# A graph layer on one core: first filter product of 28 chunks from bf16 parts, and transposed sums handed over in halves

## Chip, core and metric

The kernel runs on one core of a Trainium2 chip. The metric is the device time of one execution in microseconds (us). The engines are TensorE (PE, its weight loads PEld), VectorE (DVE), ScalarE (ACT), GpSimd (POOL) and SyncE (SP), which issues most DMAs.

## What is computed

```python
h   = relu(layernorm(x))                          # x: 100000 x 128 f32
Wij = ssp(edge_attr @ W_f1 + b_f1) @ W_f2 + b_f2  # 25000 edges, edge_attr: 25000 x 20
Wij = Wij * edge_weight[:, None]                  # ssp(t) = softplus(t) - ln 2
agg = segment_sum((h @ W_in2f)[dst] * Wij, src, 100000)
out = x + ssp(agg @ W_o1 + b_o1) @ W_o2 + b_o2
```

The edges come sorted by `dst`; `src` is random.

## The kernel before

The work has three stages.

**Preparation** (to about 97 us). The 25000 edges make 49 chunks of 512 (`CHUNKS`, four tiles of 128 each, `TPC`). The chunks from 21 (`NATURAL`) on, 28 of them, are the moved chunks: their edges are put in another order by one-hot products on PE, so that the low rows of `agg` are complete early. For that their f32 features are cut into three bf16 parts (20 features x 3 parts = 60 rows, then 9 rows of indices and weights, 80 in all with filling) and stored in DRAM as `paid`. Meanwhile POOL gathers the rows of `x`, one indirect DMA per tile, 196 in all (L549), and SP clears `agg` in DRAM.

**The chunk loop** (about 97 to 498 us). Each step `n` works on one chunk, on all engines, in an order written out by hand, with a single buffer for each intermediate. PE (`step`): `sum_pairs(n-1)` (L754), `transpose_h(n)` (L740), `sum_rows(n-1)` (L765, waits for `sumT_sb`), `sum_onward` (L777), `in2f` (L728), `filter_2` (L725, L728), `spread_last` (L783, waits for DVE's `last_sb`), then the first filter product of the next chunk: `filter_1(n+1)` with four f32 products (L715) for the natural chunks, `filter_1_rows(n+1)` with one f32 product over 97 rows (L721) for the moved ones. ACT (`step`): logarithm (L612), `evac_sumT(n-1)` (L616, PSUM to SBUF), `evac_hT` (L620), for moved chunks `cast_feats(n+1)` (L589: the 80 bf16 rows widened to f32 into `feat_rows`), `evac_sum` (L631), `evac_g` (L626), `exp_1(n+1)` (L608, waits for `a1_ps`), `centre(n+1)` (four of L638). DVE (`step`): statistics of chunks of the next group (`lead`, L973; in steps 0 to 2 of a group of seven eight instructions), `act1` (L1076), `find_pairs` (L1023 to L1032), `messages` (L1059, waits for `w_ps`), `find_onward` (L1040 to L1052). At the border between groups DVE goes round a loop.

The sums of a chunk go from `rows_io` into `agg` by four indirect adding DMAs (scatters) that POOL issues (L563), 196 in all, after the last gather. A scatter waits until the one three tiles before (`DISTANCE`), from chunk 28 (`FAR_FROM`) on four tiles before, has landed.

SP brings for each moved chunk `load_feats` (L429): 80 rows of `paid`, in runs of 128 bf16 (256 bytes), into one of four buffers (`FBUFS`), when ACT has read the buffer's last contents.

**The node stage** (about 498 us to the end). 98 blocks of 1024 nodes: SP loads a block of `agg` (L460) into one of seven slots in `edge_sb`, which the chunk loop uses until its end; PE transposes and multiplies (L869, L728, with a bias product L725), ACT and DVE apply `ssp` (L686, L691, L1231), DVE adds `x` (L1241), SP stores the block (L484). Blocks of `x` are loaded ahead (L446) into whatever is free, among that pieces of `rows_io` whose sums have been scattered. SP's order between the loops is: 14 loads of `x` into pairs of chunks of `rows_io`, pair `p` after chunk `2p+1` has been scattered; a wait for the end of the chunk loop (L475); the loads `x_ahead`, which are five into `work_sb` and then one for pair 14; then the first loads of `agg`:

```python
            def load_x_after(m, pair, spent):
                if pair is not None:
                    sp.wait_ge(sum_ps, 2 * pair + 3)
                    for j in range(TPC):
                        sp.wait_ge(scattered[j], 16 * (2 * pair + 2))
                ...
                load_x(m)

            for m in range(XEARLY, XEARLY + XFIRST):
                load_x_after(m, m - XEARLY, None)
            sp.wait_ge(fT_sb, CHUNKS)
            sp.wait_ge(onward_sb, CHUNKS)
            sp.wait_ge(sum_ps, CHUNKS)
            for load in x_ahead:
                load_x_after(*load)
```

Of the kernel before, what the change touches and what calls it, by code (L numbers as in the profile page):

```python
# [13 lines left out]
P = 128  # L14
NODES = 100000
EDGES = 25000
D = 128
# [42 lines left out]
FBUFS = 4  # L60
FLIGHTS = 20
# [63 lines left out]
def gnn_layer(nc, x, src, dst, edge_attr, edge_weight, w_in2f, w_f1, b_f1, w_f2, b_f2, w_o1, b_o1, w_o2, b_o2, out):  # L125
# [4 lines left out]
    with ExitStack() as ctx:  # L130
# [85 lines left out]
        feat_in_rows = [edge_sb[0:PAY, k * CHUNK // 2 + NATURAL * TPC * RBF :][:, 0 : CHUNK // 2].bitcast(BF16) for k in range(FBUFS)]  # L216
# [21 lines left out]
        w1_parts = sb("w1_parts", [ONE + 1, D])  # L238
        feat_rows = sb("feat_rows", [ONE + 1, CHUNK])
# [64 lines left out]
        cols_set = sem("cols_set")  # L304
        feat_in_dma = [sem(f"feat_in_dma{k}") for k in range(FBUFS)]
# [62 lines left out]
        def _(sp):  # L368
# [104 lines left out]
            sp.wait_ge(fT_sb, CHUNKS)  # L473
# [104 lines left out]
        def _(act):  # L578
# [62 lines left out]
            def step(n, first=False, ahead=2):  # L641
# [4 lines left out]
                if ahead == 3:  # L646
                    cast_feats(n + 1)
                elif ahead >= 1:
                    evac_featT(n + 1)
                if ahead == 2:  # L650
# [4 lines left out]
                if ahead >= 1:  # L655
# [16 lines left out]
            step(0, first=True)  # L672
            with act.Fori(1, NATURAL - 2) as n:
                step(n)
            step(NATURAL - 2, ahead=1)
# [598 lines left out]
```

## Time and profile before

| | us |
|---|---|
| Median of 3 runs | 885.27 (884.85 to 886.47) |
| Profiled execution | 886.41 |
| Its span | 884.3 |

| Engine | busy us | share |
|---|---|---|
| PE | 723.9 | 82% |
| PEld | 624.7 | 71% |
| DVE | 635.3 | 72% |
| ACT | 532.4 | 60% |
| POOL | 603.1 | 68% |

The profile lists for each engine what it ran, for how long, and what ended its idle time. A chain of waits follows the last instruction back to what released it. The DMA share is the mean busy share of the core's 16 DMA engines; the queue of SP (SPq) is read in its own rows. Shares are averages over three stages with different limits, so that each stage is read by itself.

### The profile page before, as it was taken

The page shows a single profiled execution, that of the slowest core. Times are in us where ns is not written, and L with a number is a line of the kernel's source. Part 1 is how long each engine was busy: PE and PEld are TensorE (multiplying, and loading weights), DVE is VectorE, ACT ScalarE, POOL GpSimd, SP SyncE. Part 2 cuts the span into 40 slices and gives each one's busy share as a digit, 9 for nine tenths or more (in the row PEclk, how much of TensorE's full clock was granted, in tenths as well). Part 3 has the DMA queues.
Part 4 walks back from the last instruction along what each step waited for, and adds up shares of the span by engine and source line. Part 5 has one row for each costly group of instructions (what it writes and reads, how often), then busy time and mean ns, then how long its engine had stood idle before and what let it go on. Part 6 is the DMA issues. An engine that isn't in the chain of part 4 may idle for free.

```text
span 884.3 us, 17079 instructions
## 1 busy us (share of the span) xinstructions
PE 723.9 (82%) x5190; PEld 624.7 (71%) x5190; DVE 635.3 (72%) x2048; ACT 532.4 (60%) x988; POOL 603.1 (68%) x450
## 2 busy tenths in 40 slices
PE   1475599999999999999999489729776899699885
PEld 1133578877877777777777379629775898599885
DVE  8897677778778787787666358418665588669785
ACT  2444366566666665656566167518665688579784
POOL 7877777777777778888867877777736354646530
PEclk9998799999999999999999889969999899989998
DMA  6799899997256666555595699999999999999998
GB/s 169 245 362 355 308 399 410 408 406 290 65 113 124 130 129 105 72 77 79 68 309 105 161 332 365 358 357 361 359 375 419 353 418 419 418 418 419 420 419 329
DMA packets 107651, 252.66 MB, mean 286 GB/s; under 512 B 23874, under 2 KB 54017, under 8 KB 101334
## 3 DMA queue, kind: packets, MB, share of 16 engines
q1 hardware_dynamic: 73110, 226.44, 67.4%
q0 software_dynamic: 34496, 25.72, 18.8%
q8 instruction: 16, 0.26, 0.1%
q14 instruction: 29, 0.24, 0.1%
HBM read 133.90 MB, written 118.20 MB: 285 GB/s over the span
## 4 chain that ended last, share of the span: by engine, by line
PE 48%; DMA 22%; ACT 16%; DVE 7%; issue 3%; SPq 3%; ACTq 1%; DVEq 0%
PE bank L728 18%; DMA edge_sb<-agg 16%; PE bank L765 6%; PE bank L869 6%; ACT work_sb L638 5%; PE bank L777 5%; DVE rows_io L1158 3%; ACT work_sb L612 3%; PE bank L721 3%; PE ps_mask L728 3%; ACT work_sb L616 3%; ACT work_sb L608 2%; PE bank L725 2%; PE bank L715 2%; DMA out_dram<-rows_io 2%
## 5 line engine op out<-in xcount | busy, mean ns | idle before, releaser
L563 POOL DMA_INDIRECT agg<-rows_io,agg_idx x196 | 304.6, 1554 | 90.0 <-issue 47.5
L549 POOL DMA_INDIRECT rows_io<-in_x_dram,dst_idx x196 | 191.5, 977 | 61.3 <-issue 59.4
L1231 DVE SCALAR_TENSOR_TENSOR act<-act,bank 128x512 f32<-128x512 f32 x196 | 134.7, 687 | 125.4 <-ACT act L691 122.2
L686 ACT ACTIVATE act<-bank,ln 128x512 f32<-128x512 f32 x196 | 134.8, 688 | 119.2 <-PE bank L869 117.0
L869 PE MATMUL bank<-ident,edge_sb 128*128 128x128 f32 x784 | 123.5, 283 | 74.3 <-DMA edge_sb<-agg 74.3
L728 PE MATMUL bank<-wo,act 128*128 128x128 f32 x1176 | 158.8, 279 | 0.2 <-DVE act L1231 0.2
L728 PEld LDWEIGHTS bank<-wo,act 128*128 128x128 f32 x1176 | 153.3, 196 | 3.9 <-issue 0.4
L869 PEld LDWEIGHTS bank<-ident,edge_sb 128*128 128x128 f32 x784 | 94.1, 146 | 80.4 <-DMA edge_sb<-agg 63.0
L691 ACT ACTIVATE act<-act,half 128x512 f32<-128x512 f32 x196 | 139.5, 712 | 0.0
L754 PE MATMUL bank<-work_sb 128*128 128x512 f32 (+3 forms) x392 | 113.9, 433 | 0.4 <-DVE work_sb L1059 0.4
L754 PEld LDWEIGHTS bank<-work_sb 128*128 128x128 f32 x392 | 72.9, 190 | 53.1 <-issue 19.9
L574 POOL TENSOR_TENSOR rows_io<-rows_io,bo_rows 128x1024 f32<-128x1024 f32 x29 | 68.6, 2366 | 57.2 <-DMA rows_io<-in_x_dram 56.8
L1059 DVE SCALAR_TENSOR_TENSOR work_sb<-bank,per_edge,work_sb 128x128 f32<-128x128 f32 x196 | 55.2, 344 | 67.5 <-PE bank L728 67.2
L1023 DVE SCALAR_TENSOR_TENSOR work_sb<-edge_sb,per_edge,ps_mask 128x512 f32<-128x512 int32 x196 | 95.3, 541 | 0.0
L608 ACT ACTIVATE work_sb<-bank,ln 128x512 f32<-128x512 f32 x49 | 33.7, 687 | 84.4 <-PE bank L721 42.5
L765 PE MATMUL bank<-wo,work_sb 128*128 128x128 f32 x392 | 56.8, 288 | 21.5 <-ACT work_sb L616 21.5
L765 PEld LDWEIGHTS bank<-wo,work_sb 128*128 128x128 f32 x392 | 47.4, 191 | 33.1 <-ACT work_sb L616 33.1
L638 ACT ACTIVATE work_sb<-rows_io,minus_mean 128x128 f32<-128x128 f32 (+1 forms) x196 | 62.0, 389 | 5.6 <-DVE per_edge L1011 5.6
L1241 DVE TENSOR_TENSOR rows_io<-bank,rows_io 128x512 f32<-128x512 f32 x93 | 63.5, 683 | 0.0
L631 ACT ACTIVATE rows_io<-bank 128x512 f32<-128x512 f32 (+1 forms) x49 | 29.3, 597 | 53.7 <-PE bank L777 53.7
L831 PE MATMUL bank<-rows_io 128*80 128x512 bf16 x112 | 30.8, 409 | 30.1 <-ACT rows_io L598 21.7
L777 PE MATMUL bank<-rows_io,work_sb 128*128 (+1 forms) x414 | 54.1, 275 | 0.0
(164 smaller groups left out, 1200.1 us busy)
## 6 DMA issues: line engine op xcount, KB each, us to landing
agg<-clear_sb SPq DMA_DIRECT2D x49, 1024.0 KB
edge_sb<-agg SPq DMA_DIRECT2D x98, 512.0 KB, 14.9
rows_io<-in_x_dram SPq DMA_DIRECT2D x62, 512.0 KB, 14.5
out_dram<-rows_io SPq DMA_DIRECT2D x61, 512.0 KB, 14.4
edge_sb<-src_padded SPq DMA_DIRECT2D x49, 256.0 KB, 4.4
clear_sb<-in_x_dram SPq DMA_DIRECT2D x21, 512.0 KB, 9.8
out_dram<-clear_sb SPq DMA_DIRECT2D x21, 512.0 KB, 14.3
work_sb<-in_x_dram SPq DMA_DIRECT2D x12, 512.0 KB, 8.0
```

The lines of the kernel that those rows point to most:

```text
L549: gp.indirect_dma_start(rows_io[:, t * D : (t + 1) * D], None, x[:, :], bass.IndirectOffsetOnAxis(dst_idx[:, t : t + 1], 0)).then_inc(gath ...
L563: gp.indirect_dma_start(agg[:, :], bass.IndirectOffsetOnAxis(agg_idx[:, t : t + 1], 0), rows_io[:, t * D : (t + 1) * D], None, compute_op= ...
L638: op = act.activation(h[:, j * P : (j + 1) * P], rows_io[:, tile_cols(t)], ACT.Relu, bias=minus_mean[:, bass.ds(t, 1)])
L686: act.activation(act2[u % RING][:, :], ps_z2[u % RING][:, :], ACT.Exp, bias=ln2[:, :]).then_inc(exp2, 1)
L691: act.activation(tile[:, :], tile[:, :], ACT.Ln, bias=half[:, :], scale=0.5).then_inc(log2, 1)
L728: mm = pe.matmul(tile, lhs[:, j * P : (j + 1) * P], w[:, :], start=parts is None, stop=True, skip_group_check=parts is not None)
L754: mm = pe.matmul(ps_sumT[:, j * P : CHUNK], msg[:, j * D : (j + 1) * D], pairs[j][:, :], start=j == 0, stop=True, skip_group_check=True,)
L765: mm = pe.matmul(ps_sum[:, j * D : (j + 1) * D], sumT[:, j * P : (j + 1) * P], wo1[:, :], start=j == 0, stop=True, skip_group_check=True,)
L777: mm = pe.matmul(ps_sum[:, to * D : (to + 1) * D], onward[i][:, to * P : (to + 1) * P], sent, start=False, stop=True, skip_group_check=True)
L869: tr = pe.transpose(ps_z2[u % RING][:, j * P : (j + 1) * P], agg_in_sb[slot][:, at : at + D], ident[:, :])
L1023: op = dve.scalar_tensor_tensor(pairs[j][:, :], src_all[:, c, j * P :], src_now[:, k : k + 1], ps_mask[:, 0 : CHUNK - j * P], ALU.is_equal ...
L1231: dve.scalar_tensor_tensor(act2[k][:, :], act2[k][:, :], LOG_CAP, ps_z2[k][:, :], ALU.min, ALU.max).then_inc(act2_sb, 1)
```

## The change

- For the moved chunks the bf16 rows go into PE as they are. `load_feats` brings the 60 feature rows twice, to partitions 0 to 59 and 64 to 123 (two DMAs, 120 rows of 256-byte runs for 80 before). `filter_1_rows` multiplies all 128 rows by `w1_high` (first part of the weights on the one copy, second part on the other, bias parts on three rows that are one) and adds a second product of 60 rows with the third part of the weights. `cast_feats` is gone from ACT.
- `load_feats` now waits for `a1_ps` (PE has read the buffer) where it waited for `fT_sb`; so does SP at the end of the chunk loop.
- `evac_sumT` evacuates two halves of 256 columns, each with its own increment; `sum_rows` waits for the first half, and before its third tile for the second.
- Preparation loses three DVE instructions (filling `feat_rows`, its bias row) and has seven small weight loads on SP for three. The weights are cut and packed by DVE in four pieces after steps 2 to 5 of the first group (21 instructions and a `nop`).
- ACT's loop over the moved chunks is a loop for what was written out; PE's two loops over them are written out.

```diff
@@ sync
-            sp.wait_ge(s_init, 10)
-            for k in range(3):
-                sp.dma_start(w1_parts[k * RBF : (k + 1) * RBF, :], w_f1[:, :]).then_inc(s_par, 16)
+            sp.wait_ge(s_init, 9)
+            for k in range(6):
+                at = k // 3 * SECOND + k % 3 * RBF
+                sp.dma_start(w1_copies[at : at + RBF, :], w_f1[:, :]).then_inc(s_copies, 16)
+            sp.dma_start(w1_copies[BIAS_AT : BIAS_AT + 3, :], b_f1.rearrange("(a d) -> a d", a=1).to_broadcast([3, D])).then_inc(s_copies, 16)
...
-                sp.wait_ge(fT_sb, max(NATURAL, n - FBUFS + 1))
-                sp.dma_start(
-                    feat_in_rows[n % FBUFS].rearrange("w (j c) -> w j c", c=P),
-                    paid[first : first + TPC, :, quarter * P : (quarter + 1) * P].rearrange("j w c -> w j c"),
-                ).then_inc(feat_in_dma[n % FBUFS], 16)
+                if n == NATURAL:
+                    sp.wait_ge(w1_set, 1)
+                elif n >= NATURAL + FBUFS:
+                    sp.wait_ge(a1_ps, n - FBUFS + 1)
+                for at in (0, SECOND):
+                    sp.dma_start(
+                        feat_in_rows[n % FBUFS][at : at + 3 * RBF, :].rearrange("w (j c) -> w j c", c=P),
+                        paid[first : first + TPC, 0 : 3 * RBF, quarter * P : (quarter + 1) * P].rearrange("j w c -> w j c"),
+                    ).then_inc(feat_in_dma[n % FBUFS], 16)
...
-            sp.wait_ge(fT_sb, CHUNKS)
+            sp.wait_ge(a1_ps, CHUNKS)
@@ scalar
-            def cast_feats(n):
-                act.wait_ge(feat_in_dma[n % FBUFS], 16 * ((n - NATURAL) // FBUFS + 1))
-                act.wait_ge(a1_ps, n)
-                act.activation(feat_rows[0:PAY, :], feat_in_rows[n % FBUFS], ACT.Copy).then_inc(fT_sb, 1)
...
-                act.activation(sumT[:, :], ps_sumT[:, :], ACT.Copy).then_inc(sumT_sb, 1)
+                for k in range(2):
+                    cols = slice(k * CHUNK // 2, (k + 1) * CHUNK // 2)
+                    act.activation(sumT[:, cols], ps_sumT[:, cols], ACT.Copy).then_inc(sumT_sb, 1)
@@ tensor
             def filter_1_rows(n):
+                if n == NATURAL:
+                    pe.wait_ge(w1_set, 2)
                 pe.wait_ge(act1_sb, n)
-                pe.wait_ge(fT_sb, n + 1)
-                pe.matmul(ps_a1[:, :], w1_parts[:, :], feat_rows[:, :], start=True, stop=True).then_inc(a1_ps, 1)
+                pe.wait_ge(feat_in_dma[n % FBUFS], 32 * ((n - NATURAL) // FBUFS + 1))
+                rows = feat_in_rows[n % FBUFS]
+                pe.matmul(ps_a1[:, :], w1_high[:, :], rows, start=True, stop=False)
+                pe.matmul(ps_a1[:, :], w1_cut[2][0 : 3 * RBF, :], rows[0 : 3 * RBF, :], start=False, stop=True).then_inc(a1_ps, 1)
...
-                pe.wait_ge(sumT_sb, n + 1)
...
+                    if j % 2 == 0:
+                        pe.wait_ge(sumT_sb, 2 * n + j // 2 + 1)
@@ vector
-            dve.memset(feat_rows[:, :], 0.0).then_inc(s_init, 1)
...
-                dve.memset(feat_rows[ONE : ONE + 1, :], 1.0).then_inc(s_init, 1)
...
-                dve.tensor_scalar(w1_parts[ONE : ONE + 1, :], b1_rows[ONE : ONE + 1, 0:D], -LN2, None, ALU.add).then_inc(s_init, 1)
...
+                elif c == 2:
+                    set_ones()
+                elif c == 3:
+                    select_rows()
+                elif c == 4:
+                    split_filter()
+                elif c == 5:
+                    pack_filter()
```

## Rows read from the trace of the kernel before

**Rows 1.** Windows: stretch, its us, busy us by engine, PE clock, DMA share, GB/s.
```profile
256.00:320.00 64.00, 60.50 (x383) 47.64 (x383) 51.13 (x237) 41.12 (x88) 47.45 (x32) 1.00 0.63 125
320.00:497.00 177.00, 167.21 (x1102) 135.03 (x1101) 130.70 (x589) 102.90 (x220) 140.67 (x91) 1.00 0.63 111
...
502.00:510.00 8.00, 0.00 (x0) 0.00 (x0) 0.00 (x0) 0.00 (x0) 6.16 (x5) 0.50 1.09 349
522.00:560.00 38.00, 35.57 (x296) 34.16 (x294) 29.52 (x46) 29.67 (x46) 28.89 (x19) 1.00 1.10 348
...
760.00:840.00 80.00, 67.52 (x578) 66.38 (x577) 61.62 (x96) 62.14 (x97) 44.97 (x19) 0.94 1.03 419
```

**Rows 2.** Chain that ended last, one late chunk: start us, us, what.
```profile
375.22 1.16 PE bank L765 x8
...
379.89 0.93 PE bank L721 x2
...
380.84 0.69 ACT work_sb L608
...
383.84 0.38 PE bank L765
```

**Rows 3.** Timeline of PE, same chunk: start, us, engine, line, operation.
```profile
378.45 0.38 PE L725 MATMUL bank<-b_parts,ones_bf 128*128 128x512 bf16 x1
...
379.72 1.08 PE L721 MATMUL bank<-feat_rows,w_parts 97*128 97x512 f32 x2
...
382.80 0.60 PE L740 MATMUL bank<-ident,work_sb 128*128 128x128 f32 x4
```

**Rows 4.** Groups by line, ACT's evacuations: busy us, mean ns, idle before.
```profile
L616 ACT ACTIVATE work_sb<-bank 128x512 f32<-128x512 f32 x49 | 28.3, 578 | 3.9 <-PE bank L754 3.9
...
L584 ACT ACTIVATE featT<-bank 80x128 f32<-80x128 f32 x21 | 5.7, 273 | 17.2 <-PE bank L708 17.2
```

**Rows 5.** Timeline of DVE: the messages of two steps, idle before them.
```profile
379.76 1.12 DVE L1059 SCALAR_TENSOR_TENSOR work_sb<-bank,per_edge,work_sb 128x128 f32<-128x128 f32 x4 [0.28 <-PE bank L728]
...
388.37 1.12 DVE L1059 SCALAR_TENSOR_TENSOR work_sb<-bank,per_edge,work_sb 128x128 f32<-128x128 f32 x4 [1.31 <-PE bank L728]
```

**Rows 6.** Timeline of SP's queue around the end of the chunk loop.
```profile
445.63 37.38 SPq L446 DMA_DIRECT2D rows_io<-in_x_dram  x14
498.00 2.34 SPq L446 DMA_DIRECT2D work_sb<-in_x_dram  x5
500.58 0.33 SPq L446 DMA_DIRECT2D rows_io<-in_x_dram  x1
501.93 1.54 SPq L460 DMA_DIRECT2D edge_sb<-agg  x3
```

**Rows 7.** Waits of SP's queue, 496 to 503 us: us in total, times, longest.
```profile
SPq L475 <- PE bank L777: 14.9, 1, 14.9
```

**Rows 8.** Waits of SP's queue, 0 to 105 us.
```profile
SPq L409 <- DVE clear_sb L960: 7.2, 1, 7.2
```

**Rows 9.** Timeline of POOL: the 13th scatter and the 120th, chunk 29's last.
```profile
281.15 1.55 POOL L563 DMA_INDIRECT agg<-rows_io,agg_idx  x1 [2.19 <-DMA agg<-rows_io,agg_idx]
...
494.09 1.55 POOL L563 DMA_INDIRECT agg<-rows_io,agg_idx  x1 [0.31 <-issue]
```

**Rows 10.** Line 563: all scatters; the landing time of the 119th and 120th.
```profile
L563 POOL DMA_INDIRECT agg<-rows_io,agg_idx x196: 1552/1553/1639, 256.9 to 649.7; - x196
...
DMA to landing us min/median/max: 3.3/3.3/3.3
```

**Rows 11.** Chain: the first load of agg; landing of the lone x load at 482.7.
```profile
501.93 9.54 DMA edge_sb<-agg
...
DMA to landing us min/median/max: 3.5/3.5/3.5
```

**Rows 12.** DMA issues: KB each, median us from issue to landing.
```profile
edge_sb<-src_padded SPq DMA_DIRECT2D x49, 256.0 KB, 4.4
...
edge_sb<-paid SPq DMA_DIRECT2D x28, 80.0 KB, 3.8
```

More of the change, by code:

```diff
@@ L60 @@
 FBUFS = 4
+SECOND = 64
+BIAS_AT = SECOND + 3 * RBF
 FLIGHTS = 20
@@ L214, in fields_at @@
             return slice(3 * RBF + 3 * k, 3 * RBF + 3 * k + 3)
-        feat_in_rows = [edge_sb[0:PAY, k * CHUNK // 2 + NATURAL * TPC * RBF :][:, 0 : CHUNK // 2].bitcast(BF16) for k in range(FBUFS)]
+        feat_in_rows = [edge_sb[:, k * CHUNK // 2 + NATURAL * TPC * RBF :][:, 0 : CHUNK // 2].bitcast(BF16) for k in range(FBUFS)]
         assert FBUFS * CHUNK // 2 <= PART * TPC * RBF
@@ L237, in gnn_layer @@
         w1_at = sb("w1_at", [ONE + 1, TPC, D])
-        w1_parts = sb("w1_parts", [ONE + 1, D])
-        feat_rows = sb("feat_rows", [ONE + 1, CHUNK])
+        w1_copies = sb("w1_copies", [P, D])
+        w1_cut = [sb(f"w1_cut{k}", [P, D], BF16) for k in range(3)]
+        w1_high = sb("w1_high", [P, D], BF16)
+        w1_rows = sb("w1_rows", [P, 4])
         bo2_parts = sb("bo2_parts", [P, TPC, D], BF16)
@@ L304, in gnn_layer @@
         cols_set = sem("cols_set")
+        s_copies = sem("s_copies")
+        w1_set = sem("w1_set")
         feat_in_dma = [sem(f"feat_in_dma{k}") for k in range(FBUFS)]
@@ L639, in centre, with step @@
                 op.then_inc(h_done, 1)
-            def step(n, first=False, ahead=2):
+            def step(n, first=False, final=False, feats_ahead=0):
                 log_1(n)
@@ L654, in step @@
                 evac_g(n, first)
-                if ahead >= 1:
+                if not final:
                     exp_1(n + 1)
@@ L671, in _ @@
             centre(0)
-            step(0, first=True)
+            step(0, first=True, feats_ahead=2)
             with act.Fori(1, NATURAL - 2) as n:
+                step(n, feats_ahead=2)
+            step(NATURAL - 2, feats_ahead=1)
+            with act.Fori(NATURAL - 1, CHUNKS - 1) as n:
                 step(n)
-            step(NATURAL - 2, ahead=1)
-            for n in range(NATURAL - 1, CHUNKS - 1):
-                step(n, ahead=3)
-            step(CHUNKS - 1, ahead=0)
+            step(CHUNKS - 1, final=True)
             evac_sumT(CHUNKS - 1)
@@ L850, in _ @@
                 step(n)
-            with pe.Fori(NATURAL - 1, FAR_FROM) as n:
+            for n in range(NATURAL - 1, FAR_FROM):
                 step(n, moved=True)
             step(FAR_FROM, moved=True, back_next=TPC)
-            with pe.Fori(FAR_FROM + 1, CHUNKS - 1) as n:
+            for n in range(FAR_FROM + 1, CHUNKS - 1):
                 step(n, moved=True, back=TPC, back_next=TPC)
@@ L1180, in set_moved, with set_ones, select_rows, split_filter @@
                 dve.nop().then_inc(cols_set, 1)
+            def set_ones():
+                dve.wait_ge(rest_set, 1)
+                for rows in feat_in_rows:
+                    op = dve.memset(rows, 1.0)
+                op.then_inc(w1_set, 1)
+            def select_rows():
+                bias_rows, shift = w1_rows[:, 0:3], w1_rows[:, 3:4]
+                bias_of = [ident[:, BIAS_AT + k : BIAS_AT + k + 1] for k in range(3)]
+                own(dve.memset(w1_rows[:, :], 0.0))
+                own(dve.tensor_tensor(shift, bias_of[0], bias_of[1], ALU.add))
+                own(dve.tensor_tensor(shift, shift, bias_of[2], ALU.add))
+                own(dve.tensor_scalar(shift, shift, -LN2, None, ALU.mult))
+                own(dve.memset(w1_rows[0 : 3 * RBF, 0:1], 1.0))
+                own(dve.memset(w1_rows[SECOND : SECOND + 3 * RBF, 1:2], 1.0))
+                own(dve.tensor_tensor(bias_rows, bias_rows, ident[:, BIAS_AT : BIAS_AT + 3], ALU.add))
+            def split_filter():
+                dve.wait_ge(s_copies, 16 * 7)
+                own(dve.tensor_scalar(w1_copies[:, :], w1_copies[:, :], w1_rows[:, 3:4], None, ALU.add))
+                for k in range(3):
+                    own(dve.tensor_copy(w1_cut[k][:, :], w1_copies[:, :]))
+                    if k < 2:
+                        own(dve.tensor_tensor(w1_copies[:, :], w1_copies[:, :], w1_cut[k][:, :], ALU.subtract))
+            def pack_filter():
+                own(dve.tensor_scalar(w1_high[:, :], w1_cut[0][:, :], w1_rows[:, 0:1], None, ALU.mult))
+                for k in (1, 2):
+                    own(dve.scalar_tensor_tensor(w1_high[:, :], w1_cut[k][:, :], w1_rows[:, k : k + 1], w1_high[:, :], ALU.mult, ALU.add))
+                dve.nop().then_inc(w1_set, 1)
             dve.memset(pay[:, :, 3 * FIELDS : PAY], 0.0).then_inc(part_cut, 1)
```

14 lines of the change are left out of this document (6 added, 8 removed).

## Prediction

> **What bounds the kernel now.** I read the windows by stage first. In the chunk loop PE is busy 94% of the time (167.2 of 177 us) and the DMA engines only 63%; from 502 us to the end the DMA share is 1.03 to 1.10, so that the node stage is bound by the bytes it moves [rows 1]. Then the chain of waits, for what sets one step of the chunk loop: PE from `sum_rows` to the first filter product, then ACT (exponential, centring, logarithm, evacuation of the transposed sums), back to `sum_rows`, 383.84 - 375.22 = 8.62 us for a late chunk [rows 2]. So both edits lie on the path that sets the loop. Then the point at which the two stages meet, in SP's queue: SP waits 14.9 us for the end of the chunk loop, until 497.9 [rows 7], issues five loads of x into `work_sb`, one into pair 14 of `rows_io`, and at 501.93 the first load of agg [rows 6]. That load needs 9.54 us, and PE starts the node stage with it at 511.5 [rows 11].
>
> The load for pair 14 needs more than the end of the loop: chunks 28 and 29 must be scattered. POOL's scatters are a stream of their own, which starts after the last gather at 256.9 and ends at 649.7 + 1.6 [rows 10], some 20 chunks behind the loop. One takes 1.55 + 0.31 = 1.86 us of POOL [rows 9]. The 120th, the last of chunk 29, starts at 494.09 and lands 3.3 us later, at 497.4 [rows 9, 10]: half a microsecond before the loop ends. Now the two limits fall together. The loop can get faster, the scatters do not.
>
> **The change part by part.**
>
> *First product of a moved chunk.* Out of the chain goes an f32 product over 512 columns, 0.93 us until ACT's exponential [rows 2], 1.08 us from its own start [rows 3]. In come two bf16 products over 512 columns. The nearest row is the bias product L725, bf16 with 512 columns: 0.38 us, and the f32 product behind it starts 0.22 us after it (378.67, after L725 at 378.45) [rows 3]. Two of them take 0.22 + 0.38 = 0.60 us, which is 0.48 less. Bounds: 0.70 less if only one shows, 0.32 less if they don't overlap at all (0.76). The features are ready (loaded several steps ahead, 3.8 us of landing [rows 12]), so the new wait on PE costs nothing; the widening copy lay on ACT where ACT waited anyway, before `evac_sum`, and gives nothing.
>
> *Halves.* 128x512 takes 578 ns, 80x128 takes 273 ns [rows 4]; on the line between them 256 columns take 375 ns. `sum_rows` starts 0.20 us earlier; bounds 0 and 0.31. It can use this: the transposes before it end at 382.80 + 0.60 = 383.40, 0.44 before it starts [rows 2, 3], and they too come earlier, as `sum_pairs` follows the shorter filter product. The second half costs ACT some 0.1 us more, in front of `evac_hT`, which in2f needs only 2 us later.
>
> *DVE.* What is late next is DVE. In the first step of a group its messages start only 0.28 us after it was free, in the second 1.31 us [rows 5]. So in the first step of a group DVE takes 8.62 - 0.28 = 8.34 us of its own and nearly nothing is gained; in the others the 0.68 fits. I count those six steps (7, 14, to 42) as no gain: 24 x 0.48 + 42 x 0.20 = 11.5 + 8.4 = 19.9 us. The weights' preparation is 21 DVE instructions after steps 2 to 5; at 0.28 us (1.12 / 4, rows of 128x128, [rows 5]) 5.9 us, of which some 4 x 1.31 hide in those steps' idle time: costs 0.7, between 0 and 6. The loop ends 19 us earlier, at about 479; bounds by the terms above: 24 x 0.32 less 6, or 2 us, and 24 x 0.70 + 42 x 0.31 = 30 us. Without the edit of the evacuation it would be 11.
>
> *Preparation.* SP issues four DMAs more, at 2.34 / 5 = 0.47 us each 1.9 us [rows 6]; behind them SP waits 7.2 us for the clearing rows anyway [rows 8]. DVE has three short instructions fewer, before points where it waits for ACT or PE. I take nothing for both; if that cover is gone, 1.9 us more.
>
> *Where the gain goes.* SP's wait for the end of the loop was 14.9 us: it had issued the 14th load of x at 482.7, when chunk 27 was scattered [rows 6, 7]. With the loop done at 479 it goes on at 482.8, issues the five loads into `work_sb` by 485.5, and these move while the DMA engines have room. Then it stands at pair 14, until 497.4 as before. The stall that was the loop's becomes a wait for a scatter. It holds for every loop end before some 488 us, that is for every loop gain above 10 us.
>
> How far does the scatter of chunk 29 move? Without a wait it would start at 256.9 + 119 x 1.86 = 478.2; it starts at 494.1, so 16 us of its time are waits for landings, like the 2.19 before the 13th [rows 9, 10]. They come when an x load is under way. The same loads still cross it, and two things are added: the feature loads move 120 rows for 80, and the five loads into `work_sb` now cross chunk 28. With a wait four back it has 4 x 1.86 = 7.4 us to land, against 3.3 in quiet. I take +1.5 us, between -4 and +8: chunk 29 is in at 498.9.
>
> Then: pair 14 load, and from it to the first load of agg 501.93 - 500.58 = 1.35 us, with some 0.2 ahead: issued at 500.5. In front of it in the queue is one load and not six. Alone such a load lands in 3.5 us, behind six in 9.54 [rows 11]; I take 4.0. PE starts at 504.5 where it started at 511.5: 7.0 us earlier. By bytes: five loads of 0.524 MB at 349 GB/s are 7.5 us of DMA work that leaves the saturated stretch, which starts at 499.1 for 498.0: 6.4, nearly the same.
>
> What of it reaches the end? The node stage runs at the DMA's pace, 419 GB/s when alone, and 348 GB/s beside the scatters, of which 19 x 65.5 KB in 38 us = 33 GB/s are the scatters' own [rows 1]. The scatters are not done earlier, so 7.0 us more of shared time bring 7.0 x 315 / 419 = 5.3 us.
>
> The Trainium skill (DMA: Bandwidth & Descriptors, Where 436 GB/s comes from) says that between HBM and SBUF the HBM side binds at about 358 GB/s per core. By that the gain at the end would be 7.0 x 315 / 358 = 6.2 us; the row has 419 GB/s over 80 us of such transfers and decides.
>
> **Sum.** 884.3 - 5.3 = 879.0 us of span; the profiled execution took 886.41, 1.1 above the median of 885.27. The median goes to **880.0 us**, 0.6% less. The loop's 19 us do not show in it.
>
> **The rivals.**
>
> *The loop's gain passes through* (0.07). Against it stands the wait for pair 14 and the landing at 497.4 [rows 6, 10]; for it, that 16 us of the scatters' time are waits, and a loop that ends earlier could place the loads of x where they meet fewer. If half of those waits went, chunk 29 would be in at 489.4 and PE would start at 495.0, 16.5 us earlier: 885.3 - 16.5 x 0.75 = 872.9 us.
>
> *The gate moves later and eats the gain* (0.18). The added feature rows are small transfers. 80 KB in 256-byte runs take 3.8 us where 256 KB in long runs take 4.4 [rows 12], so they cost by count, and there are half as many again. A scatter three back has 3 x 1.86 - 0.3 = 5.3 us to land. If twelve of the loads push one scatter past that by 0.5 us each, the gate drifts by 6, PE starts 2.5 us earlier and the end comes 1.9 us earlier: 883.4.
>
> *Slower* (0.06). The same mechanism beyond its turning point: PE starts at 503.0 plus the drift, so from a drift of 8.5 us on it starts later than before. If each of the 21 feature loads that cross scatters three back costs 0.6 us, the drift is 12.6, PE starts 4.1 us later, and the time is 885.3 + 3.1 = 888.4. For it: the scatter that was waited for 2.19 us, 0.3 of them issue, took 5.3 + 1.9 = 7.2 us to land [rows 9]. Against it: in quiet they take 3.3 [rows 10], 2 us short of the limit.
>
> The Trainium skill (DMA: Bandwidth & Descriptors, Specifications) says that below 512 bytes a DMA does read-modify-write and misses line rate. By that rule the doubled loads of 256-byte runs are the wrong thing to add, and the last two cases, 883.4 or 888.4, would be the likely ones; this trace agrees so far as 80 KB land hardly sooner than 256 KB.
>
> *The loop does not get faster* (0.06): DVE binds in every step, or the written-out PE program is fetched too slowly. If the loop gains 4 us, SP issues the five loads at 494 and the gate is not reached: some 3 us at the end, 882.3.
>
> **How the numbers follow.** The forecast has 0.63. Its own bounds: a drift of the gate between -1.5 and +4 us starts PE between 501.5 and 507.0, 10.0 to 4.5 us earlier, and times 0.75 that is 877.8 to 881.9 at the end. The range takes in the drift of 6 and half of the fast rival: 876.5 to 884.0. A change of 0.2% (1.8 us) is about what a measurement of this kernel can tell from none, so faster means below 883.5: 0.63 + 0.07 + 0.06 + half of the 0.18, less a reserve: 0.81. Same, up to 887.0: 0.13. Slower: 0.06.
>
> **What the profile would show.** Right: steps of the late chunks of 7.9 to 8.0 us except the first of each group of seven; `sum_rows` of chunk 48 near 478; SP's long wait no longer at L475's successor but at the wait for `scattered` in front of pair 14, ending near 499; chunk 29's last scatter at 494 to 497; the first agg load landing in about 4 us; PE starting the node stage near 504.5; the last scatter still near 650; the windows of the node stage still at 350 and 419 GB/s. Wrong: if PE starts before 500 the gate is not where I put it; if the 120th scatter starts after 500 the small loads cost what the rival says; if PE starts near 504 but the end moves by less than 3 us or by more than 7, the node stage is not paced by its bytes.

## Result and profile after the change

| | before | after |
|---|---|---|
| Median of 20 runs each | 886.45 us (884.66 to 890.88) | 883.32 us (879.18 to 886.36) |
| Profiled execution, its span | 886.41, 884.3 | 883.84, 882.1 |

The ratio of the changed kernel to the kernel before, measured side by side, is 0.9959 with a 95% interval of 0.9949 to 0.997. It is faster by 3.1 us by the medians (3.6 by the ratio), of 5.3 forecast. The chunk loop ends 18.0 us earlier, and some five sixths of that do not arrive.

The windows of the changed kernel, read as [rows 1] (stretch, its us, busy us of PE, PEld, DVE, ACT and POOL, PE clock, DMA share, GB/s):

```profile
256.00:320.00 64.00, 62.19 (x412) 49.13 (x411) 54.55 (x251) 38.76 (x90) 46.40 (x30) 1.00 0.71 140
320.00:479.00 159.00, 155.35 (x1048) 124.91 (x1048) 124.03 (x556) 89.87 (x211) 125.96 (x82) 1.00 0.63 115
...
484.00:494.00 10.00, 0.00 (x0) 0.00 (x0) 0.00 (x0) 0.00 (x0) 6.43 (x6) 0.50 1.04 329
494.00:500.00 6.00, 0.00 (x0) 0.00 (x0) 0.00 (x0) 0.00 (x0) 5.08 (x4) 0.50 0.43 38
500.00:510.00 10.00, 2.72 (x13) 2.75 (x14) 0.00 (x0) 1.43 (x3) 7.30 (x5) 0.50 1.03 326
...
522.00:560.00 38.00, 33.82 (x282) 32.47 (x281) 27.65 (x44) 27.95 (x44) 28.79 (x19) 1.00 1.10 346
...
760.00:840.00 80.00, 68.59 (x591) 67.46 (x590) 63.07 (x99) 63.52 (x100) 44.99 (x19) 0.94 1.03 419
```

The new hole is in the middle. From 484 to 494 the five loads of x fill the DMA engines; from 494 to 500 the DMA engines are 43% busy with 38 GB/s, which are the scatters. PE does nothing in either stretch. The two rates of the node stage, 346 and 419 GB/s, are those of [rows 1].

What stands in the hole is seen in SP's queue (start, us from the first issue to the end of the last, line, operation), which answers to [rows 6]:

```profile
435.13 47.43 SPq L458 DMA_DIRECT2D rows_io<-in_x_dram  x14
482.72 2.32 SPq L458 DMA_DIRECT2D work_sb<-in_x_dram  x5
499.21 0.33 SPq L458 DMA_DIRECT2D rows_io<-in_x_dram  x1
500.56 9.01 SPq L472 DMA_DIRECT2D edge_sb<-agg  x8
```

and in the waits of that queue from 440 to 515 us (us in total, times, longest), where the one that ended the loop in [rows 7] is gone:

```profile
SPq L478 <- DMA agg<-rows_io,agg_idx: 54.0, 8, 12.5
```

L478 waits for `scattered` in front of an x load. The last of these waits, in front of pair 14, lies between the five loads (done at 485.0) and the load at 499.2. The timeline of POOL has what it waits for: the 118th scatter, held back 2.35 us, and the 120th, the last of chunk 29, which answers to the second of [rows 9]:

```profile
492.10 1.55 POOL L575 DMA_INDIRECT agg<-rows_io,agg_idx  x1 [2.35 <-DMA agg<-rows_io,agg_idx]
493.96 1.55 POOL L575 DMA_INDIRECT agg<-rows_io,agg_idx  x1 [0.30 <-issue]
495.81 1.55 POOL L575 DMA_INDIRECT agg<-rows_io,agg_idx  x1 [0.30 <-issue]
```

PE starts the node stage 6.7 us after SP issues the first load of agg (timeline of PE; in brackets the idle time before it). That is 4.3 us earlier than in the kernel before:

```profile
507.28 1.09 PE L881 MATMUL bank<-ident,edge_sb 128*128 128x128 f32 x4 [27.46 <-DMA edge_sb<-agg]
```

A late step of the loop now takes 8.09 us for 8.62, and its chain of waits has changed in kind. Where [rows 2] went through ACT, it now stays on PE (start, us, what):

```profile
384.87 0.17 PE bank L795 x3
385.03 0.22 PE bank L731
385.25 0.32 PE bank L732
385.57 2.35 PE bank L765 x8
387.92 0.44 PE bank L751 x4
388.36 0.13 issue
388.49 1.13 PE bank L777 x8
389.62 1.34 PE bank L789 x12
```

The timeline of PE for the same stretch answers to [rows 3]:

```profile
384.87 0.38 PE L731 MATMUL bank<-edge_sb,w_high 128*128 128x512 bf16 x1
385.18 0.39 PE L732 MATMUL bank<-edge_sb,w_cut 60*128 60x512 bf16 x1
385.50 2.42 PE L765 MATMUL bank<-work_sb 128*128 128x512 f32 x8
387.76 0.60 PE L751 MATMUL bank<-ident,work_sb 128*128 128x128 f32 x4
```

The second product starts 0.31 us after the first, not 0.22. And ACT's groups answer to [rows 4]; a half takes 371 ns, where 375 had been read off the line between two shapes:

```profile
L625 ACT ACTIVATE work_sb<-bank 128x256 f32<-128x256 f32 x98 | 31.4, 371 | 4.0 <-PE bank L765 4.0
```

### The profile page after: what moved, and what is told of

It reads as the page before. It is cut to its first block, busy times and chain, and to the rows that moved or that the text cites. A ratio compares the mean times of both kernels' runs of the same rounds, so it can differ in the third digit from the quotient of the medians.

```text
span 882.1 us, 17130 instructions
## 1 busy us (share of the span) xinstructions
PE 721.1 (82%) x5190; PEld 621.3 (70%) x5190; DVE 639.9 (73%) x2065; ACT 520.9 (59%) x1009; POOL 602.0 (68%) x450
## 4 chain that ended last, share of the span: by engine, by line
PE 51%; DMA 23%; DVE 9%; ACT 5%; issue 5%; POOL 4%; SPq 2%; ACTq 1%; DVEq 0%; POOLq 0%
PE bank L739 16%; DMA edge_sb<-agg 15%; PE bank L765 7%; DMA agg<-rows_io,agg_idx 6%; PE bank L777 6%; PE bank L881 5%; PE bank L789 5%; POOL agg L575 4%; DVE rows_io L1167 3%; PE ps_mask L739 3%; PE bank L722 2%; PE bank L736 2%; ACT work_sb L647 2%; PE bank L751 1%; DMA edge_sb<-in_edge_attr_dram 1%
## 5 line engine op out<-in xcount | busy, mean ns | idle before, releaser
L765 PE MATMUL bank<-work_sb 128*128 128x512 f32 (+3 forms) x392 | 116.9, 441 | 0.4 <-DVE work_sb L1068 0.4
L765 PEld LDWEIGHTS bank<-work_sb 128*128 128x128 f32 x392 | 70.7, 190 | 45.9 <-issue 19.4
L640 ACT ACTIVATE rows_io<-bank 128x512 f32 (+1 forms) x49 | 29.3, 597 | 63.7 <-PE bank L789 63.7
L647 ACT ACTIVATE work_sb<-rows_io,minus_mean 128x128 f32 (+1 forms) x196 | 62.0, 389 | 5.6 <-DVE per_edge L1020 5.6
L739 PEld LDWEIGHTS bank<-w,work_sb 128*128 128x128 f32 x392 | 53.2, 197 | 2.0
```

Source lines behind the costliest of these rows:

```text
L647: op = act.activation(h[:, j * P : (j + 1) * P], rows_io[:, tile_cols(t)], ACT.Relu, bias=minus_mean[:, bass.ds(t, 1)])
L739: mm = pe.matmul(tile, lhs[:, j * P : (j + 1) * P], w[:, :], start=parts is None, stop=True, skip_group_check=parts is not None)
L765: mm = pe.matmul(ps_sumT[:, j * P : CHUNK], msg[:, j * D : (j + 1) * D], pairs[j][:, :], start=j == 0, stop=True, skip_group_check=True,)
```

## The experiments

Theory: the node stage starts when SP gets past its wait for chunk 29's last scatter, in front of the x load for pair 14, and the loop's end no longer matters. Below, this wait is called the gate, and the lead of a kernel is how much earlier than in the kernel before (511.60) its PE starts the node stage. Each kernel was timed against the kernel before in five rounds; the ratios are from all of its executions, the other columns from one profiled execution each. One table serves all; the last column but one counts from the first scatter to the 120th (237.2 us in the kernel before, of which 16.1 are waits), so that a later start of the stream does not disturb it.

| kernel | last `sum_onward` starts | first agg issued | PE starts | PE after issue | scatters 1 to 120 | ratio (95%) |
|---|---|---|---|---|---|---|
| before | 496.35 | 501.93 | 511.60 | 9.7 | 237.2 | 1 |
| after | 478.32 | 500.56 | 507.28 | 6.7 | 240.1 | 0.9959 (0.9949 to 0.997) |
| before_halves | 487.61 | 501.87 | 507.26 | 5.4 | 237.0 | 0.9940 (0.9926 to 0.9954) |
| after_whole | 486.51 | 501.36 | 506.46 | 5.1 | 240.3 | 0.9959 (0.9946 to 0.9972) |
| before_x0 | 496.21 | 501.39 | 510.00 | 8.6 | 237.1 | 0.9995 (0.9984 to 1.0006) |
| after_x0 | 479.69 | 486.99 | 496.68 | 9.7 | 240.1 | 0.9889 (0.9875 to 0.9903) |
| one_product | 476.76 | 497.74 | 503.46 | 5.7 | 236.4 | 0.9939 (0.9921 to 0.9956) |
| third | 478.93 | 500.96 | 506.89 | 5.9 | 240.0 | 0.9981 (0.9968 to 0.9994) |
| single_copy | 479.01 | 498.03 | 502.78 | 4.8 | 237.3 | 0.9934 (0.9919 to 0.995) |
| spaced | 478.46 | 501.34 | 507.10 | 5.8 | 240.8 | 0.9969 (0.9958 to 0.998) |
| agg_first | 479.04 | 483.18 | 488.89 | 5.7 | 237.6 | 0.9866 (0.9845 to 0.9886) |
| none_in_front | 481.95 | 484.93 | 488.76 | 3.8 | 239.5 | 0.9864 (0.9847 to 0.9881) |
| act_double | 478.98 | 482.70 | 488.31 | 5.6 | 237.8 | 0.9855 (0.9838 to 0.9871) |
| halves_agg_first | 484.67 | 487.29 | 490.83 | 3.5 | 235.8 | 0.9904 (0.9887 to 0.992) |

### Is it the wait for pair 14?

The wait is taken out of the path of the agg loads, in the changed kernel and in the kernel before (`after_x0`, `before_x0`):

```diff
-X_AHEAD = 1
+X_AHEAD = 0
```

> The changed kernel with X_AHEAD = 0: the load of x into pair 14 is issued beside block 0, behind the first seven loads of agg, so that SP no longer waits for the scatter of chunk 29 in front of them. My theory (that wait is what keeps the loop's 18 us from the node stage): the loads of agg start at 485 instead of 500.6, PE starts the node stage near 494 instead of 507.3, and with the share of a lead that reached the end so far (2.2 to 3.1 us of 4.3, so 0.5 to 0.7) the kernel takes 6 to 9 us less than the changed one, ratio to before 0.986 to 0.989. Rival A (the end is set by the bytes and the scatters alone, and an earlier start finds the DMA engines taken): PE starts early, but the end moves by under 2 us, ratio 0.994 to 0.996. Rival B (the gate is not this wait): PE still starts after 504.

> The kernel before with X_AHEAD = 0. My theory: there the end of the loop (497.9) sets the start, and chunk 29 has landed by then, so the wait costs nothing; one issue less stands ahead of the loads of agg, and one load less in front of the first in the queue. PE starts 1 to 2 us earlier, the end comes 0.5 to 1.5 us earlier, ratio to before 0.998 to 0.9995. Rival (the order of the loads matters by itself, whatever the loop does): as much gained here as in the changed kernel, ratio 0.990 or less.

SP's queue of `after_x0`:

```profile
481.96 0.33 SPq L458 DMA_DIRECT2D rows_io<-in_x_dram  x1
482.45 3.52 SPq L458 DMA_DIRECT2D work_sb<-in_x_dram  x5
486.99 11.98 SPq L472 DMA_DIRECT2D edge_sb<-agg  x8
```

The hole is filled, as the same stretches of its windows show (484 to 510):

```profile
484.00:494.00 10.00, 0.00 (x0) 0.00 (x0) 0.00 (x0) 0.00 (x0) 6.29 (x5) 0.54 1.03 329
494.00:500.00 6.00, 3.32 (x16) 3.27 (x16) 0.01 (x1) 2.03 (x4) 5.08 (x4) 0.50 1.10 373
500.00:510.00 10.00, 9.51 (x76) 8.93 (x75) 6.95 (x11) 8.34 (x14) 7.26 (x5) 0.91 1.02 293
```

The agg loads go out at 487.0, PE starts at 496.7 (each some 2 to 3 us later than expected), and the kernel takes 0.9889 of the kernel before; in the kernel before the same edit gives nothing that can be told from noise (0.9995). So one line of planning, worth nothing before the change, is worth 0.7% after it. Rivals A and B of the first expectation fall: the DMA engines had room, and the wait was the gate.

### Does the size of the loop's gain matter?

`before_halves` is the kernel before with the halves alone; `after_whole` is the changed kernel with them undone, so the bf16 products alone. The edit that the one adds and the other removes:

```diff
-                act.activation(sumT[:, :], ps_sumT[:, :], ACT.Copy).then_inc(sumT_sb, 1)
+                for k in range(2):
+                    cols = slice(k * CHUNK // 2, (k + 1) * CHUNK // 2)
+                    act.activation(sumT[:, cols], ps_sumT[:, cols], ACT.Copy).then_inc(sumT_sb, 1)
...
-                pe.wait_ge(sumT_sb, n + 1)
...
+                    if j % 2 == 0:
+                        pe.wait_ge(sumT_sb, 2 * n + j // 2 + 1)
```

> The kernel before with the halves alone, the f32 filter product kept. Loop steps 0.2 us shorter, the last sum_onward some 8 to 9 us earlier, near 489.5, issue of five loads done by 492.5, then the wait for chunk 29 until 497.4 as in the kernel before (no doubled loads that delay it). My theory (what counts is the wait for chunk 29): the first load of agg is issued at 499, lands in about 6.6 us, PE starts near 505.5: nearly the whole gain of the change or a little more, ratio 0.995 to 0.996. Rival (the gain goes with the end of the loop): 8.4 of 18.1 us, so 45% of the gain, ratio 0.998.

> The changed kernel with the evacuation of the transposed sums whole again (bf16 products alone). Late steps 8.2 to 8.3 us, the last sum_onward 10 to 13 us earlier than before, near 486, the five loads issued by 490, the wait for chunk 29 until 499 as in the changed kernel. My theory: same time as the changed kernel, ratio 0.995 to 0.997. Rival (the gain goes with the end of the loop): 12 of 18.1 us, two thirds of the gain, ratio 0.9973. Second rival (the halves bring nothing to the steps, as PE is the bound of a late step now): loop steps as in the changed kernel.

The loop ends 8.7 and 9.8 us earlier, about half of what the whole change brings, and the time is that of the changed kernel: 0.9959 for `after_whole`, and 0.9940 for `before_halves`, whose interval overlaps the changed kernel's. Either edit alone is enough to reach the gate. In SP's queue of `before_halves` the loads into `work_sb` wait for the loop until 489.3, and the load for pair 14 goes out when it does in the kernel before:

```profile
489.26 2.42 SPq L446 DMA_DIRECT2D work_sb<-in_x_dram  x5
500.52 0.33 SPq L446 DMA_DIRECT2D rows_io<-in_x_dram  x1
501.87 7.68 SPq L460 DMA_DIRECT2D edge_sb<-agg  x8
```

The expectation for `before_halves` had the ratio at 0.995 to 0.996 and PE at 505.5, and its two terms missed. The 120th scatter starts at 494.51 there, but the load for pair 14, which waits for it, goes out only at 500.5, six microseconds later and not 3.3: the five loads went out just before that. And the first agg load lands in 5.4 us and not in 6.6. So the gate opens no earlier than in the kernel before, and the lead of PE (4.3 us) comes wholly from the landing of the first agg load, 5.4 us for 9.7, as five loads are no longer just in front of it.

The two kernels also give the price of each edit in a late step (8.62 before): the halves alone 8.40, the bf16 products alone 8.24, both 8.09. So 0.22 and 0.38, and together 0.53, 0.07 less than their sum.

### What bounds a late step now?

`one_product` leaves out the product with the third parts of the weights for the moved chunks:

```diff
-                pe.matmul(ps_a1[:, :], w1_high[:, :], rows, start=True, stop=False)
-                pe.matmul(ps_a1[:, :], w1_cut[2][0 : 3 * RBF, :], rows[0 : 3 * RBF, :], start=False, stop=True).then_inc(a1_ps, 1)
+                pe.matmul(ps_a1[:, :], w1_high[:, :], rows, start=True, stop=True).then_inc(a1_ps, 1)
```

> The changed kernel without the second bf16 product (w1_cut[2]), so the smallest parts of the weights are left out for the moved chunks. Two questions. What bounds a late step (8.09 us)? If PE does, as the chain of waits of the changed kernel has it, it falls by the 0.31 us at which the product behind it started, to 7.78; if DVE or ACT does, it stays near 8.05. Does the end feel the loop? By the theory of the wait for chunk 29 nothing comes of 6 to 8 us of earlier loop end: ratio to before as the changed kernel, 0.995 to 0.997. If the loop's end counted in the proportion of the change (3.1 of 18.1 us), 1.2 us less: 0.9945.

Timeline of PE in a late step:

```profile
384.70 0.38 PE L731 MATMUL bank<-edge_sb,w_high 128*128 128x512 bf16 x1
385.24 2.39 PE L764 MATMUL bank<-work_sb 128*128 128x512 f32 x8 [0.15 <-DVE work_sb L1067]
387.47 0.60 PE L750 MATMUL bank<-ident,work_sb 128*128 128x128 f32 x4
```

The step falls to 7.97 us, by 0.12 and not by 0.31: once the second product is gone, PE waits 0.15 us for DVE's messages. So PE is the bound at 8.09 and DVE's messages are next, 0.12 below. Neither pure theory held. The time missed the expectation too: 0.9939 lies below 0.995 to 0.997, and its interval (0.9921 to 0.9956) holds the 0.9945 of the rival, by which the loop's end counts. By the time alone the rival can't be ruled out. The profile speaks against it: the gate itself opened 2.8 us earlier here, with 236.4 us for scatters 1 to 120 where the changed kernel took 240.1, while the loop ended only 1.6 us earlier and long before it. Why the scatters waited less in this execution no run tells.

### What do the doubled small loads cost?

`third` adds a third load of the 60 rows into columns that nothing reads. `single_copy` takes the second load away, and PE waits for one; the middle parts of the weights then meet ones in place of features, so that this part of the filter is left out for the moved chunks:

```diff
-                for at in (0, SECOND):
+                for at in (0,):
```

> The changed kernel with the 60 rows of each moved chunk loaded a third time, into columns that nothing reads, on semaphores of their own: 28 small transfers more, each of 61 KB in runs of 256 bytes, all beside the scatters. Theory of the prediction's rivals (a small load costs the scatters by its count): the 120th scatter, 19.0 us late by waits in the changed kernel and 16.1 in the kernel before, is late by another 3 us or more, starts after 498.5, and the end moves by 2 us or more, ratio 0.998 or more. My theory now (the scatters wait for each other's landings where loads of x and several doubled loads cross them, and four tiles back they have slack): under 2 us more, ratio 0.995 to 0.9975.

> The changed kernel without the second of the two feature loads (rows 64 to 123 of the operand keep ones, so the middle parts of the weights are applied to ones: that part of the filter is left out for the moved chunks); the products, their shapes and the loop's timing stay. It prices the doubled small loads, 28 DMAs of 61 KB. If they cost by count, as the two kernels without them (halves alone, 0.9940) and with a third copy (0.9981) around the changed kernel (0.9959) suggest: 1.5 to 2 us less than the changed kernel, ratio 0.9935 to 0.9945, and the 120th scatter late by 16 us of waits, not 19. If those differences were scatter between executions: 0.995 to 0.997.

Without the second load the first 120 scatters take what they take in the kernel before (237.3 us), the first agg load goes out at 498.03, 2.5 us before the changed kernel's, and the ratio is 0.9934: 0.0025, or 2.2 us, less than the changed kernel with its doubled loads. With the third copy it is about as much more, 0.9981. Either interval still touches that of the changed kernel (0.9949 to 0.997), but between none added and two added, 0.9919 to 0.995 and 0.9968 to 0.9994, there is a gap: 4.2 us for 56 loads. So it is shown that such loads cost time, and the share of the 28 that the change adds is half of it by interpolation. The profiled execution of `third`, though, has the gate no later than the changed kernel's (240.0 us), so there the place of the cost is not seen. My theory for `third` fell in its time and held in its profile; the rival's held in its time alone.

Whether the doubled loads hold up the scatters is less clear. In the six kernels of the table with one feature load a chunk the first 120 scatters take 235.8 to 237.8 us; of the eight with two or three, six take 239.5 to 240.8, but `one_product` 236.4 and `agg_first` 237.6.

The loads themselves are a small part of the DMA's work. From 320 to 440 us, first of `single_copy`, then of `third` (windows as above):

```profile
320.00:440.00 120.00, 117.70 (x796) 94.41 (x795) 97.03 (x439) 69.24 (x163) 97.86 (x63) 1.00 0.57 87
```

```profile
320.00:440.00 120.00, 117.06 (x783) 94.52 (x797) 96.80 (x439) 69.24 (x163) 97.13 (x63) 1.00 0.63 100
```

For 13 GB/s more the DMA share rises by 0.06; in the node stage a share of 0.06 carries 24 GB/s (419 at 1.03). So these transfers move at about half the rate of the long ones, as far as shares of two digits tell. The Trainium skill (DMA: Bandwidth & Descriptors, Specifications) says that transfers below 512 bytes fall short of line rate, and puts a read-modify-write beside it; the two rows agree with the first half, and no run here shows the second.

### Why did the first agg load take 6.7 us and not 4.0 us?

`spaced` lets SP wait for the first agg load before it issues the others:

```diff
             for m in range(ASLOTS):
                 load_agg(m, m)
+                if m == 0:
+                    sp.wait_ge(agg_in[0], 16)
```

> The changed kernel; SP issues the first load of agg and waits until it has landed before it issues the next six. It tells what made that load take 6.6 us where I had forecast 4.0. Theory 1 (the six issued behind it share the DMA engines with it): it lands in 3.5 to 4.5 us with only the load of x for pair 14 in front, PE starts near 504.8. Theory 2 (the load in front of it and the scatters make it wait): still 6 us or more, PE starts at 507 as before. For the end: the DMA engines are idle for part of the wait, so the other six come 4 to 5 us later and the whole is the same or up to 3 us slower than the changed kernel, ratio 0.995 to 0.999.

Its chain of waits (start, us, what) has the first load, with the load for pair 14 issued 1.35 us before it, and the second, which is alone:

```profile
501.34 5.62 DMA edge_sb<-agg
506.96 0.02 issue
506.98 3.87 DMA edge_sb<-agg
```

Theory 1 falls: with nothing behind it the first load still takes 5.6 us. The time (0.9969) is as expected. To see whether what stands in front counts, `agg_first` has `X_AHEAD = 0` and puts the five loads into `work_sb` behind the agg loads, and `none_in_front` the load for pair 13 too:

```diff
-            for load in x_ahead:
-                load_x_after(*load)
...
             for m in range(ASLOTS):
                 load_agg(m, m)
+            for load in x_ahead:
+                load_x_after(*load)
```

```diff
-XFIRST = 14
+XFIRST = 13
```

> The changed kernel with X_AHEAD = 0 and the five loads of x into work_sb behind the first seven loads of agg instead of in front. With X_AHEAD = 0 alone the first load of agg was issued at 486.99 and landed 9.7 us later behind five loads, and PE started at 496.7. Theory (what stands in front in the queues makes the landing): issued near 484, lands in 5 to 7 us, PE starts near 490; the bytes are the same, so of these 6.5 us a part of 0.3 to 0.6 reaches the end: 2 to 4 us less than with X_AHEAD = 0, ratio 0.9845 to 0.987. Rival (the node stage is paced by its bytes from 484 on, whatever their order): same as X_AHEAD = 0 alone, 0.988 to 0.990.

> The kernel with the loads of agg first, and XFIRST = 13: the load of x for pair 13 goes beside block 0 too, so that no load is issued just ahead of the first load of agg. With one in front (issued 1.1 to 1.5 us earlier) it took 5.1 to 6.7 us in seven kernels, and the second load of agg in the spaced kernel, alone, took 3.9. If the load in front makes the difference: it lands in 3.6 to 4.4 us, PE starts at 486.5 to 487.5. If the scatters do (one lands at the same time in any case): 5 us or more as before. The end moves by 0 to 1 us: ratio 0.984 to 0.987.

In `agg_first` the agg load goes out at 483.18 and PE starts at 488.89, 5.7 us later, as expected; that is 7.8 us before `after_x0`. The ratio, 0.9866, is what my theory had, but its interval (0.9845 to 0.9886) overlaps that of `after_x0` (0.9875 to 0.9903). In `none_in_front` the agg load is issued at 484.93 and PE starts at 488.76, 3.8 us later, as expected:

```profile
484.93 3.50 SPq L472 DMA_DIRECT2D edge_sb<-agg  x7
488.47 2.70 SPq L458 DMA_DIRECT2D work_sb<-in_x_dram  x5
```

The loop ended 2.9 us later in this execution than in that of `agg_first`, so PE started no earlier than there, and not at the 486.5 to 487.5 that I expected; the ratios are the same (0.9864 and 0.9866). What a shorter landing brings at the end, no run shows.

Over all kernels, from issue to PE's start: with nothing just in front 3.5 and 3.8 us (and 3.9 for the second load of `spaced`), with one load 1.3 to 1.5 us ahead 4.8 to 6.7 in nine kernels, behind five or six 8.6 to 9.7 in three. The Trainium skill (DMA: Bandwidth & Descriptors, Anatomy of one DMA — SWDGE (gpsimd) path) gives a DMA that GpSimd issues a fixed 2.0 us and its bytes at 436 GB/s, by which an estimate for 524 KB is 3.2 us; the lone load here, issued by SyncE, took 3.5 to 3.9.

### A version that beats both

`act_double` is `agg_first` with a single feature load; ACT writes the second copy from the first, at the place of the former widening copy, and PE waits for `doubled`. The computation is whole. Its central lines:

```diff
+            def double_feats(n):
+                rows = feat_in_rows[n % FBUFS]
+                act.wait_ge(feat_in_dma[n % FBUFS], 16 * ((n - NATURAL) // FBUFS + 1))
+                act.wait_ge(a1_ps, n)
+                act.activation(rows[SECOND : SECOND + 3 * RBF, :], rows[0 : 3 * RBF, :], ACT.Copy).then_inc(doubled, 1)
```

> The kernel with the loads of agg first; the second copy of the 60 feature rows is written by ScalarE from the first (one Copy 60x512 bf16 a chunk, put where the kernel before had its widening copy, in front of the evacuation that waits 2 us for PE) and not by a DMA. The computation is whole. If a small load costs the run by its count, 1.5 to 2 us less than with both loads: ratio 0.9845 to 0.985. If not, 0.986 to 0.988; if ScalarE is late with it, late steps of the loop grow beyond 8.1 us, and the end stays, since the loop does not set it.

873.33 us, 0.9855 of the kernel before (0.9838 to 0.9871), clearly faster than the changed kernel. It has the lowest median of all, but `agg_first` and `none_in_front` can't be told from it. Late steps stay at 8.09 us with the copy in them (628 ns each), so ACT hides it. The ratio lies between the two that I had expected (0.9845 to 0.985, 0.986 to 0.988), so this pair does not show that the small loads cost anything.

`halves_agg_first` asks the opposite question, what the bf16 products are worth with the gate gone: the kernel before with the halves, `X_AHEAD = 0` and the agg loads first.

> The kernel before with the halves alone (f32 filter product, its widening copy, one feature load per chunk), X_AHEAD = 0 and the loads of agg first. It asks what the bf16 products are worth once nothing but the loop keeps the first load of agg back. With the halves alone the loop ended at 489.1, so the first load of agg goes out near 489.8 and lands in 4 to 5.5 us: PE starts at 494 to 495.5, 16 to 17.5 us before the kernel before. In the runs so far 0.5 to 0.7 of such a lead reached the end (14.9 gave 9.8, 8.8 gave 5.9, 22.7 gave 11.9): 9 to 11 us, ratio 0.9875 to 0.990, so 2 to 4 us more than with the bf16 products (0.9855). Rival (the node stage is full and the loop's end still does not count): 0.985 to 0.987.

0.9904, or 4.3 us more than `act_double` (0.9855), and the intervals don't meet. There the loop's end holds the first agg load back: `sum_onward` of the last chunk starts at 484.67, and 2.6 us later the load goes out. So the bf16 products, which add nothing to the halves in the change as it was made, are worth 0.5% in this order of the queue. How, is only partly seen: PE starts 2.5 us later than in `act_double`, and the two profiled executions are 2.9 us apart (876.22 and 873.33), not 4.3. Both numbers of the expectation missed: PE started at 490.83 and not at 494 to 495.5, and the ratio is still above 0.9875 to 0.990: of a lead of 20.8 us only 8.5 reached the end, less than half.

## Why the prediction was right, and where it missed

- **The gate: right.** The long wait of SP moved from the loop's end to the scatter of chunk 29; the first agg load was forecast at 500.5 and went out at 500.56. `after_x0` and `before_x0` show that this wait held back the larger part of the loop's gain: without it 9.8 us reach the end, with it 3.1. The prediction let it bind only for a gain of the loop above 10 us; in `before_halves` it bound at 8.7.
- **Loop end: right in sum, partly by errors that cancel.** Forecast 19 us, measured 18.0. Of these 1.7 are that the loop's steps begin earlier (`sum_rows` of the first chunk starts at 105.9 for 107.6; over the kernels here it lies between 105.2 and 109.4, so this is between executions), 16.3 the loop's own. The halves: 0.20 forecast, 0.22 measured. The bf16 pair: 0.48 forecast, 0.38 measured. The step that failed is the spacing of the two products: I took 0.22 us from a bias product followed by another operand, and the second one started 0.31 after the first. Then PE itself became the bound, which I had not named, and took 0.07 more: 8.09 us for a late step where I had 7.9 to 8.0. Against this, the six first-of-group steps, which I counted as no gain, gained like the others: all late steps take 8.08 to 8.10, but for one of 8.24 and one of 8.54. So the idle time of 0.28 us in [rows 5] did not mean that DVE limits the whole step. The preparation of the weights cost 0.75 us in steps 2 to 5 (forecast 0.7).
- **Drift of the gate: right in size.** Forecast +1.5 us for the start of the 120th scatter, measured 495.81 - 494.09 = +1.7. It hides two terms: the scatters began 1.2 us earlier, and waited 2.9 us more. Of the 2.9 only 0.9 had come about by the 116th scatter (timeline of POOL, before and after; the first starts at 256.87 and 255.69):

```profile
486.66 1.55 POOL L563 DMA_INDIRECT agg<-rows_io,agg_idx  x1 [0.30 <-issue]
486.33 1.55 POOL L575 DMA_INDIRECT agg<-rows_io,agg_idx  x1 [0.30 <-issue]
```

  The other 2.0 are the one wait before the 118th, behind the five loads into `work_sb` that SP issues from 482.7 on. The prediction had named both, these loads and the doubled ones. In `single_copy`, with the same five loads and no doubled ones, the 118th waits as well (1.54 us of idle time for 2.35). So the rival of the small loads explains at most 0.9 us and a part of the 2.0, where it had priced 6.
- **Landing of the first agg load: this step failed.** I took 4.0 us, and it was 6.7. 4.0 is what a load takes alone; I gave the x load for pair 14, issued 1.35 us before, next to nothing. With one load in front the nine kernels have 4.8 to 6.7. PE started at 507.28 and not at 504.5, its lead came out at 4.3 us and not 7.0, and with the share below this accounts for the missing 2 us: 4.3 x 0.75 = 3.2, against 3.1 by the medians and 3.6 by the ratio.
- **What passes through: right in size here, not shown as a mechanism.** 0.75 forecast; 3.1 of 4.3 us is 0.72 (0.84 by the ratio), and 0.66 in `after_x0` (9.8 of 14.9) and `single_copy` (5.9 of 8.8). But it is no constant, as a fixed ratio of two rates would be: for small leads it goes from 0.36 (`third`, 1.7 of 4.7) to 1.2 (`before_halves`, 5.3 of 4.3), where an interval is 2 to 3 us wide, and for leads over 20 us it is 0.4 to 0.55. So that the sum came out so close is in part luck. Late in the node stage the DMA engines again moved 419 GB/s over 80 us. The Trainium skill (DMA: Bandwidth & Descriptors, Where 436 GB/s comes from) has about 358 GB/s as what binds there; the row decides against it, as it did in the prediction.

The range, 876.5 to 884.0, held the 883.32, near its slow end, and 0.1 us from the time of the rival in which the gate moves by 6 us (883.4). The time alone would not tell the two apart; the profile does: the gate opened when forecast, and the landing behind it was too long.

Still open: why a third copy costs time without moving the gate in its profile, why the scatters of `one_product` waited 3.7 us less than those of the changed kernel, and where leads over 20 us lose half of themselves.

## What to carry to other kernels

Ask of every stage that gets faster which wait stands behind it in the queue, and when that one ends: here the second condition had ended only half a microsecond before the first, and most of the gain stopped there. The same profile then names the next edit, and an edit that was worth nothing (`X_AHEAD = 0`, 0.9995) becomes the larger part of the whole. When a load is the one that everything waits for, put it in front of the queue: here it landed 1 to 3 us later with one 512 KB load just ahead of it, and 5 to 6 us later with five. Then measure the whole kernel: of the 7.8 us by which PE started earlier from `after_x0` to `agg_first`, some 2 us reached the end, and that is not clear of noise.

## What the runs showed of the hardware

- Landing of a 512 KB load, issue to use: 3.5 to 3.9 us alone, 4.8 to 6.7 with one just in front, 8.6 to 9.7 behind five or six; six behind it add no more than the spread hides (5.8 without them, in `spaced`).
- A scatter of 128 rows lands in 3.3 us in quiet [rows 10]; after five 512 KB loads (`before_halves`) the 117th to the 119th took 7.0 to 8.2 us, and the 120th about 6.
- Two bf16 products of 512 columns with different weights start 0.31 us apart, at the full granted clock (1.00 in the windows above); the PEld row of the second shows 0.26 us idle with nothing awaited:

```profile
384.82 0.10 PEld L731 LDWEIGHTS bank<-edge_sb,w_high 128*128 128x128 bf16 x1
385.18 0.09 PEld L732 LDWEIGHTS bank<-edge_sb,w_cut 60*128 60x128 bf16 x1 [0.26 <-issue]
```

- Loads of 61 KB in runs of 256 bytes beside the scatters cost the run 4.2 us for 56 of them (`third` against `single_copy`), though no wait of PE in the loop ends with one of them.
